# Region attention placed beside token normalising, patch projection beside the expansion

## The chip, the cores and the metric

One Trainium2 chip, eight of its cores. Every core runs the same program on the same batch up to the point where the images are shared out; the time is that of the slowest core in microseconds, the median over runs. It is read from a profile of one execution, on core 5, the slowest of that execution.

## What is computed

```python
# x: 32 images, 16 channels, 64x64. 4 windows of 32x32, each of 16 patches of 8x8x16 = 1024 numbers
fl = _ln(patches_of(x), pn_g, pn_b)
pw = _attn(fl, Wqk_p, PDH);  pv = _heads(fl @ Wv_p)
pf = einsum(pw, pv) + _dwconv(pv, conv_p_w, conv_p_b, PPW)
pf = _merge(pf) @ Wout_p                       # patch projection
pooled = x.mean over 4x4 pixels
ww = _attn(_ln(pl, pln_g, pln_b), Wqk_w, WDH)  # region attention, 4x4 windows per head
wfeat = diag_scaled of ww (at least 0.5) * pf, by head
xw = x as 4 windows of 16384 pixels
wv = _heads(_ln(xw, wn_g, wn_b) @ Wv_w)        # 16384 x 1024 weights
wf = _merge(nds of ww * wv + _dwconv(wv, conv_w_w, ...)) @ Wout_w   # expansion, 1024 x 16384
out = wfeat + wf, as image, + x
```

Behind it come a layer that predicts offsets and samples the image, and two residual convolution layers; they are not touched.

## The kernel before

All this is float32. Products that need few bits are split: a "coarse" part rounded to fp32r and a "fine" remainder, and three fp32r matmuls replace one of float32 (a float32 matmul of 512 columns is two instructions of TensorE in the profile).

- `normalize_tokens`: 16 tiles of 128 tokens x 1024. VectorE takes statistics and normalises, TensorE transposes eight 128x128 blocks, ScalarE applies gain and shift (`full`) and rounds to `coarse`, GpSimd subtracts to `fine`.
- `attend_patches`: projections and attention on the features that stay in SBUF, by head and chunk of 512 tokens; results go to `mixed` in DRAM.
- `project_patches`: 16 tiles of 128 tokens; each 48 fp32r matmuls with `Wout_p`, copied out to `patches` in DRAM. Beside it the window pixels are loaded (8 MB, they stay in SBUF) and measured, and pooled.
- `attend_windows`: 64 `Wqk_w` matmul instructions on the pooled rows, then the value loop of 32 groups. For each, ScalarE normalises 512 pixel columns, TensorE transposes them (L854), ScalarE applies gain and shift (L919) and TensorE multiplies by two 1 MB slots of `Wv_w` (L879), a ring of four. TensorE turns the next group before it multiplies the present one. The region scores and weights are worked out on VectorE underneath. At the end values are exchanged between partitions by small DMAs, mixed, and transposed into `wf_t`.
- `expand_windows`: 32 rows; each takes 2 MB of `Wout_w` (ring of four, two of them loaded beforehand), 16 matmul instructions (L1071), and VectorE adds `kept` times the patches read back from DRAM, and the pixels (L1085, L1101). Four lines at a time are stored to `attended`.

Each stage is a block of its own, with a barrier of all engines between. Nothing is scheduled by a planner: the order on an engine is the order in which the code is written, and each engine works it off strictly, with semaphore waits. A DMA queue issues in its engine's order too.

## Time and profile before

| | us |
|---|---|
| median of three runs | 3104.47 (2951.65 to 3115.6) |
| the profiled execution | 2937.21 |
| its span, core 5 | 2935.4 |
| spans of the eight cores | 2897.8 to 2935.4 |
| TensorE busy | 2619.4 (89%) |
| VectorE, ScalarE, GpSimd busy | 1465.3, 1372.3, 918.1 |
| bytes by DMA | 298.39 MB |

Busy times are sums over a stretch. The granted clock is a mean over it, in parts of TensorE's full speed (PEclk). The DMA share is the mean busy share of the core's 16 DMA engines.

### The profile page before, as it was taken

Reading aid. Unit: us, or ns where it says so; the run is one execution under the profiler, and the core shown is the slowest. Engines: PE = TensorE matmul, PEld = TensorE weight load, DVE = VectorE, ACT = ScalarE, POOL = GpSimd, SP = SyncE. Lnnn points to the kernel's source line nnn. Section 1 sums busy time; section 2 is a strip of 40 time slices with the busy share of each in tenths; the row PEclk is TensorE's granted clock in tenths of the full one; section 3 lists DMA queues with packets and bytes.
Section 4 is the critical chain, followed back from the end, with each engine's and each line's share of the span. In section 5 each row is a group of like instructions: output and inputs, shape, how many; then the busy total and the mean of one; then the engine's idle time right before and its main releaser. Section 6 shows DMA issues by size and latency. Waiting matters only on the chain. (4 is left out here: it accounts for less than half of the span.)

```text
span 2935.4 us, 52596 instructions; the slowest of 8 cores (2897.8 to 2935.4 us)
## 1 busy us (share of the span) xinstructions
PE 2619.4 (89%) x20368; PEld 1320.7 (45%) x20368; DVE 1465.3 (50%) x2439; ACT 1372.3 (47%) x1768; POOL 918.1 (31%) x1256
## 2 busy tenths in 40 slices
PE   3699999996998999799968349999999999999969
PEld 2588888884785444333422013333333333333322
DVE  8355555555340100222233246766666777777742
ACT  6322222222121333000002159999999999999930
POOL 3211111110200100000022146666666666666631
PEclk9999999997998999777868669999999999999989
DMA  3011111111635999899968920000000111111121
GB/s 116 27 36 37 37 37 36 37 65 54 208 129 145 298 288 288 233 311 283 305 159 182 150 80 24 26 26 26 25 26 27 35 34 34 33 33 36 37 55 46
DMA packets 171215, 298.39 MB, mean 102 GB/s; under 512 B 51172, under 2 KB 132088, under 8 KB 155064
## 3 DMA queue, kind: packets, MB, share of 16 engines
q1 hardware_dynamic: 131320, 185.74, 23.2%
q10 hardware_dynamic: 32480, 87.04, 10.4%
q0 software_dynamic: 7168, 22.26, 2.4%
q8 instruction: 163, 2.67, 0.4%
q14 instruction: 84, 0.69, 0.1%
HBM read 237.28 MB, written 53.50 MB: 99 GB/s over the span
## 5 line engine op out<-in xcount | busy, mean ns | idle before, releaser
L1787 ACT ACTIVATE smp_away<-smp_t 128x1024 int32<-128x1024 f32 (+1 forms) x1056 | 1008.3, 1012 | 74.7 <-PE smp_t L1696 56.1
L1798 DVE SCALAR_TENSOR_TENSOR smp_picked<-smp_away,smp_line 128x512 f32<-128x512 int32 x1024 | 658.0, 684 | 321.4 <-PE smp_line L1730 313.9
L1896 POOL TENSOR_SCALAR smp_near<-smp_away 128x512 f32<-128x512 int32 (+1 forms) x1056 | 671.0, 638 | 405.8 <-ACT smp_away L1787 382.0
L1730 PE MATMUL smp_line<-smp_near,ready_image 64*64 64x512 f32 (+1 forms) x4352 | 547.4, 577 | 9.4 <-DVE smp_picked L1798 8.3
L1692 PE MATMUL smp_t<-ready_coords,ready_spread 64*64 64x512 bf16 x2048 | 406.1, 390 | 38.1 <-PEq L37 36.3
L1696 PE MATMUL smp_t<-ready_coords,ready_spread 64*64 64x512 bf16 x2048 | 402.0, 390 | 0.0
L1751 PE MATMUL smp_value_ps<-smp_picked,ready_fold 128*32 128x256 f32 x4096 | 327.2, 391 | 0.8 <-DVE smp_picked L1798 0.8
L294 PE MATMUL att_proj<-feats_coarse,att_w_coarse 128*128 128x512 f32 x768 | 306.0, 398 | 17.0 <-POOL att_w_fine L480 17.0
L296 PE MATMUL att_proj<-feats_fine,att_w_coarse 128*128 128x512 f32 x768 | 300.2, 391 | 0.0
L295 PE MATMUL att_proj<-feats_coarse,att_w_fine 128*128 128x512 f32 x768 | 299.6, 390 | 0.0
L1692 PEld LDWEIGHTS smp_t<-ready_coords,ready_spread 64*64 64x64 bf16 x2048 | 112.9, 105 | 376.6 <-issue 187.4
L879 PE MATMUL win_v_ps<-win_slots,win_x_t 128*128 128x512 f32 x512 | 227.9, 599 | 3.1 <-ACT win_x_t L919 3.1
L447 DVE SCALAR_TENSOR_TENSOR att_conv<-att_v_pad,att_tap,att_conv 128x480 f32<-128x480 f32 (+1 forms) x256 | 215.1, 840 | 9.0
L1751 PEld LDWEIGHTS smp_value_ps<-smp_picked,ready_fold 128*32 128x32 f32 x4096 | 80.5, 108 | 288.4 <-issue 249.5
L1271 ACT ACTIVATE off_sign<-off_raw,off_bias 128x64 bf16<-128x64 f32 x8 | 2.5, 313 | 440.1 <-PE off_raw L1250 326.4
L1250 PE MATMUL off_raw<-off_x_in,off_band 128*32 128x512 f32 x768 | 97.5, 675 | 87.0 <-DMA off_x_in<-attended 87.0
L1344 POOL DMA_DIRECT2D off_own_rows<-in_own_rows_dram x1 | 0.6, 602 | 550.9 <-POOLq L37 550.9
L294 PEld LDWEIGHTS att_proj<-feats_coarse,att_w_coarse 128*128 128x128 f32 x768 | 144.9, 189 | 45.4 <-issue 17.4
L1730 PEld LDWEIGHTS smp_line<-smp_near,ready_image 64*64 64x64 f32 x4352 | 143.8, 131 | 40.0 <-DVE smp_picked L1798 33.1
L296 PEld LDWEIGHTS att_proj<-feats_fine,att_w_coarse 128*128 128x128 f32 x768 | 144.6, 188 | 31.3
L295 PEld LDWEIGHTS att_proj<-feats_coarse,att_w_fine 128*128 128x128 f32 x768 | 145.0, 189 | 28.4
L1071 PE MATMUL exp_acc<-window_w,window_mix 128*128 128x512 f32 x256 | 141.4, 722 | 15.3 <-DMA window_w<-in_Wout_w_dram 13.8
(202 smaller groups left out, 2731.6 us busy)
## 6 DMA issues: line engine op xcount, KB each, us to landing
win_slots<-in_Wv_w_dram SPq DMA_DIRECT2D x64, 1024.0 KB
exp_w<-in_Wout_w_dram ACTq DMA_DIRECT2D x16, 2048.0 KB
window_w<-in_Wout_w_dram ACTq DMA_DIRECT2D x14, 2048.0 KB
planes<-off_out ACTq DMA_DIRECT2D x8, 1536.0 KB, 19.2
ready_coords<-planes SPq DMA_DIRECT2D x256, 48.0 KB
attended<-exp_lines SPq DMA_DIRECT2D x16, 528.0 KB, 21.8
off_x_in<-attended SPq DMA_DIRECT2D x8, 1056.0 KB
ln_x<-in_tokens_dram SPq DMA_DIRECT2D x16, 512.0 KB
```

The costliest lines, as they stand in the source:

```text
L294: pe.matmul(proj[a][:], w_coarse[a][:, c, :], feats_coarse[:, c, x], start=c == 0, stop=False)
L295: pe.matmul(proj[a][:], w_fine[a][:, c, :], feats_coarse[:, c, x], start=False, stop=False)
L296: last = pe.matmul(proj[a][:], w_coarse[a][:, c, :], feats_fine[:, c, x], start=False, stop=c == KC - 1)
L447: link(dve.scalar_tensor_tensor(acc, src, tap[:, t:t + 1], acc, ALU.mult, ALU.add))
L879: last = pe.matmul(v_ps[j][:], x_t[n][:, c, :], slots[s][:, at:at + COLS], start=first and n == 0 and c == 0, stop=last_turn and n == BODY ...
L1692: pe.matmul(t[half * SIDE:(half + 1) * SIDE, 0, :], spread[0:XROW, 0, half * SIDE:(half + 1) * SIDE], pixels[0:XROW, at * n:(at + 1) * n], ...
L1696: last = pe.matmul(t[half * SIDE:(half + 1) * SIDE, 1, :], spread[XROW:FULL, 0, i * SIDE:(i + 1) * SIDE], pixels[XROW:FULL, k * n:(k + 1) ...
L1730: last = pe.matmul(line[half * SIDE:(half + 1) * SIDE, 0:n], image[slot][i * SIDE:(i + 1) * SIDE, :], rhs, start=True, stop=True)
L1751: last = pe.matmul(value_ps[r * QUARTER:(r + 1) * QUARTER, at], fold[:, row, :], picked[(2 * g + i) % (2 * GROUP)][:, e * HALF:(e + 1) * H ...
L1787: act.activation(away[step % AWAY_RING][:, :, 0:n], t_ps[s][:, :, 0:n], ACT.Abs, scale=ONE).then_inc(away_done, 1)
L1798: dve.scalar_tensor_tensor(to, by, ONE, line, ALU.subtract, ALU.mult).then_inc(picked_done, 1)
L1896: pool.tensor_scalar(near[w % X_RING][:, 0:n], away[step % AWAY_RING][:, 0, 0:n], -1.0 / ONE, 1.0, ALU.mult, ALU.add).then_inc(weight_done, 1)
```

## The change

`normalize_and_attend` takes the place of `normalize_tokens` and `attend_windows` and stands first, ahead of `attend_patches`. It first measures and pools the pixels in 16 parts (from a copy, `pool_pixels`, laid out so that one reduce gives a pooled number), finishing three token tiles among them. The mean and root of the 128 window rows are spread over partitions by two small matmuls (`spread`). Then 32 groups as before, but the pixels come already transposed from the host (`windows_t`), VectorE normalises them in place with two operations, and ScalarE applies gain and shift in place. The other 13 token tiles are worked off after the groups 1, 3, 5 to 25 (`TILE_AT`). The rings are of three slots for weights and pixels, two for tokens.

The second part, `expand_windows`, takes in `project_patches`: `Wout_p` is split there, for each of 16 token positions the 48 fp32r matmuls (`rows_of_patches`) put 128 tokens' patches in PSUM (`own_ps`), and VectorE uses them from there for two rows. `patches` in DRAM is gone, the pixels are loaded again, and lines are stored two at a time instead of four. `attend_patches` now writes its result in the order of token positions. Token and pixel layouts are made on the host.

```diff
+            for k in range(PARTS_):
+                since(sp, part_done, k + 1 - STAT_RING)
+                sp.dma_start(ring[:, k % STAT_RING, :], ins["pool_pixels"][:, k * PART:(k + 1) * PART]
+                             ).then_inc(part_loaded[k % STAT_RING], 16)
...
+            for k in range(QK_SLOTS):
+                since(sp, slot_used, k + 1 - RING)
+                sp.dma_start(slots[k % RING][:], ins["Wqk_w"][k * P:(k + 1) * P, :]).then_inc(slot_loaded[k % RING], 16)
...
+            for i in range(V_SLOTS):
+                k = QK_SLOTS + i
+                sp.wait_ge(slot_used, k + 1 - RING)
+                sp.dma_start(slots[k % RING][:], ins["Wv_w"][i]).then_inc(slot_loaded[k % RING], 16)
+                g = i // PER_GROUP + 1
+                if i % PER_GROUP == 0 and WX_RING <= g < GROUPS:
+                    assert k + 1 - RING >= QK_SLOTS + (g - WX_RING + 1) * PER_GROUP
+                    sp.dma_start(wx[g % WX_RING][:].rearrange("p c n -> p (c n)"), ins["windows_t"][g]
+                                 ).then_inc(wx_loaded[g % WX_RING], 16)
...
+            def turn_tile(n):
+                pe.wait_ge(xn_done, n + 1)
+                for half in range(HALVES):
+                    t = bank(tile_unit(n, half))
+                    for c in range(UNIT):
+                        k = half * UNIT + c
+                        last = pe.transpose(t[:, c, :], x[n % X_RING][:, k * P:(k + 1) * P], ident[:])
+                    last.then_inc(turned_done, 1)
...
+            def spread_rows():
+                pe.wait_ge(diag_done, 3)
+                t = bank(SPREAD_UNIT)
+                for a in range(2):
+                    last = pe.matmul(t[:, a, :], ones, diag[:, a, :], start=True, stop=True)
+                last.then_inc(turned_done, 1)
...
+            def project(g):
+                pe.wait_ge(wx_done, g + 1)
+                for c in range(UNIT):
+                    k = QK_SLOTS + g * PER_GROUP + c // 2
+                    if c % 2 == 0:
+                        pe.wait_ge(slot_loaded[k % RING], slot_loads(k) * 16)
+                    for j in range(DIM // COLS):
+                        at = c % 2 * DIM + j * COLS
+                        last = pe.matmul(v_ps[j][:], wx[g % WX_RING][:, c, :], slots[k % RING][:, at:at + COLS],
+                                         start=g == 0 and c == 0, stop=g == GROUPS - 1 and c == UNIT - 1)
+                    if c % 2:
+                        last.then_inc(slot_used, 1)
+            for n in range(HEAD):
+                turn_tile(n)
+            spread_rows()
+            for half in range(HALVES):
+                turn_pooled(half)
+            project_pooled()
+            for g in range(GROUPS):
+                project(g)
+                if g in TILE_AT:
+                    turn_tile(TILE_AT[g])
...
+            def scale_tile(n):
+                for half in range(HALVES):
+                    u, unit = n * HALVES + half, tile_unit(n, half)
+                    act.wait_ge(turned_done, unit + 1)
+                    since(act, fine_done, u - 1)
+                    for c in range(UNIT):
+                        k = half * UNIT + c
+                        last = act.activation(full[:, u % 2, c, :], turned[unit % 2][:, c, :], ACT.Identity,
+                                              bias=b_col[:, k:k + 1], scale=g_col[:, k:k + 1])
+                    last.then_inc(full_done, 1)
+                    act.wait_ge(full_done, u + 1)
+                    act.activation(coarse[:, half * UNIT:(half + 1) * UNIT, n * P:(n + 1) * P], full[:, u % 2], ACT.Copy
+                                   ).then_inc(coarse_done, 1)
+            def scale_group(g):
+                act.wait_ge(wx_normed, g + 1)
+                for c in range(UNIT):
+                    k = g * UNIT + c
+                    last = act.activation(wx[g % WX_RING][:, c, :], wx[g % WX_RING][:, c, :], ACT.Identity,
+                                          bias=win_b[:, k:k + 1], scale=win_g[:, k:k + 1])
+                last.then_inc(wx_done, 1)
...
+            for half in range(HALVES):
...
+            for g in range(GROUPS):
+                if g == 2:
+                    act.wait_ge(slot_used, QK_SLOTS)
+                    for j in range(SLOT // COLS):
+                        act.activation(qk[:, j * COLS:(j + 1) * COLS], qk_ps[j][:], ACT.Copy).then_inc(qk_copied, 1)
+                if g == PROB_AT:
+                    act.wait_ge(moved_done, 1)
+                    act.activation(prob[:], score[:], ACT.Exp, scale=SCALE).then_inc(prob_done, 1)
+                scale_group(g)
+                if g in TILE_AT:
+                    scale_tile(TILE_AT[g])
+                    if TILE_AT[g] + 1 < TILES:
+                        root(TILE_AT[g] + 1)
...
+            def finish(n):
+                s, t = n % 2, x[n % X_RING]
+                inverse_root(dve, var[s][:], std[s][:], rstd[s][:], work[s][:], std_done, chain, n)
+                dve.tensor_scalar(t[:], t[:], moments[s][:, 0:1], rstd[s][:, 0:1], ALU.subtract, ALU.mult).then_inc(xn_done, 1)
...
+            def measure_part(k):
+                s, per, pools = k % STAT_RING, PART // COLS, PART // POOL ** 2
+                dve.wait_ge(part_loaded[s], (k // STAT_RING + 1) * 16)
+                for c in range(per):
+                    dve.bn_stats(win_stats[:, k * per + c, :], ring[:, s, c * COLS:(c + 1) * COLS])
+                dve.tensor_reduce(pooled[:, k * pools:(k + 1) * pools], ring[:, s, :].rearrange("p (a c) -> p a c", c=POOL ** 2),
+                                  AX.X, ALU.add).then_inc(part_done, 1)
...
+            def normalize_group(g):
+                s = g % WX_RING
+                dve.wait_ge(wx_loaded[s], (g // WX_RING + 1) * 16)
+                dve.tensor_tensor(wx[s][:], wx[s][:], spread[:, 0, :].unsqueeze(1).broadcast_to([P, UNIT, P]), ALU.mult
+                                  ).then_inc(wx_scaled, 1)
+                dve.wait_ge(wx_scaled, g + 1)
+                dve.tensor_tensor(wx[s][:], wx[s][:], spread[:, 1, :].unsqueeze(1).broadcast_to([P, UNIT, P]), ALU.add
+                                  ).then_inc(wx_normed, 1)
...
+            dve.wait_ge(spread_ready, 1)
+            for g in range(GROUPS):
+                normalize_group(g)
+                if g in TILE_AT:
+                    finish(TILE_AT[g])
+                    if TILE_AT[g] + 1 < TILES:
+                        measure(TILE_AT[g] + 1)
+                if g == SCORE_AT:
+                    score_windows()
+                if g == SHARE_AT:
+                    share_out()
+                if g == COEF_AT:
+                    weigh_values()
...
+                inner = conv[:].rearrange("p (b g c) -> p b g c", b=WIN, c=GP)[:, :, :, 0:GRID]
+                dve.tensor_tensor(result[s][:].rearrange("p (g c b) -> p b g c", g=GRID, c=GRID),
+                                  mix_ps[:].rearrange("p (b g c) -> p b g c", b=WIN, c=GRID), inner, ALU.add
+                                  ).then_inc(result_done, 1)
...
+            def load_row(n):
+                since(sp, acc_done, n + 1 - RING)
+                sp.dma_start(w[n % RING][:].rearrange("p h n -> p (h n)"), w_rows[n]).then_inc(row_loaded[n % RING], 16)
+            def load_tokens(k):
+                since(sp, x_split, k * TOGETHER)
+                for j in range(WINS):
+                    at = (j * SEQ_LEN + k * TOGETHER) * BATCH
+                    sp.dma_start(x[:, :, j, :], mixed[:, :, at:at + TOGETHER * BATCH].rearrange("h d n -> d h n")
+                                 ).then_inc(x_loaded, 16)
+            load_row(0)
+            load_tokens(0)
+            load_row(1)
...
+            load_row(2)
+            for n in range(RING, ROWS):
+                k, at = divmod(n, PER_TOKEN * TOGETHER)
+                if k and at == 1:
+                    load_tokens(k)
+                load_row(n)
...
+            def load_pixels(t):
+                since(pool, base_done, (t - 1) * PER_TOKEN)
+                pool.dma_start(pix[t % 2][:], pixels[:, t * PER_TOKEN * ROW:(t + 1) * PER_TOKEN * ROW]
+                               ).then_inc(pix_loaded[t % 2], 16)
...
+            def rows_of_windows(t):
+                for n in range(t * PER_TOKEN, (t + 1) * PER_TOKEN):
+                    pe.wait_ge(row_loaded[n % RING], (n // RING + 1) * 16)
+                    since(pe, line_done, n - ACCS + 1)
+                    for h in range(HEADS):
+                        last = pe.matmul(acc[n % ACCS][:], wf_t[:, h, :], w[n % RING][:, h, :], start=h == 0, stop=h == HEADS - 1)
+                    last.then_inc(acc_done, 1)
...
+            def rows_of_patches(t):
+                s = t % 2
+                pe.wait_ge(x_split, t + 1)
+                since(pe, base_done, (t - 1) * PER_TOKEN)
+                for j in range(HALVES):
+                    for h in range(HEADS):
+                        if t == 0 and j == 0:
+                            pe.wait_ge(w_split, h + 1)
+                        cols = slice(j * COLS, (j + 1) * COLS)
+                        pe.matmul(own_ps[s][j][:], x_coarse[s][:, h, :], w_coarse[:, h, cols], start=h == 0, stop=False)
+                        pe.matmul(own_ps[s][j][:], x_fine[s][:, h, :], w_coarse[:, h, cols], start=False, stop=False)
+                        last = pe.matmul(own_ps[s][j][:], x_coarse[s][:, h, :], w_fine[:, h, cols],
+                                         start=False, stop=h == HEADS - 1)
+                    last.then_inc(own_done, 1)
+            rows_of_windows(0)
+            rows_of_windows(1)
+            rows_of_patches(0)
+            for t in range(1, SEQ_LEN):
+                rows_of_patches(t)
+                if t + 1 < SEQ_LEN:
+                    rows_of_windows(t + 1)
...
+            def coarse_x(t):
+                act.wait_ge(x_loaded, (t // TOGETHER + 1) * 16 * WINS)
+                since(act, own_done, (t - 1) * HALVES)
+                at = t % TOGETHER * BATCH
+                act.activation(x_coarse[t % 2][:].rearrange("p h (j b) -> p h j b", j=WINS), x[:, :, :, at:at + BATCH], ACT.Copy
+                               ).then_inc(x_coarse_done, 1)
+            def store_lines(n):
+                phase, g, _ = place(n)
+                act.wait_ge(line_done, n + 1)
+                for bottom in range(2):
+                    at, first = phase % 2 * HALF + bottom * BATCH, g - (PAIRED - 1) + bottom * (ROWS // PHASES)
+                    act.dma_start(attended[:, phase, :, first:first + PAIRED, :], lines[phase // 2][at:at + BATCH]
+                                  ).then_inc(lines_stored[phase], 16)
...
+            for t in range(SEQ_LEN):
+                if t + 1 < SEQ_LEN:
+                    coarse_x(t + 1)
+                for n in range(t * PER_TOKEN, (t + 1) * PER_TOKEN):
+                    if place(n)[2] == PAIRED - 1:
+                        store_lines(n)
+            for r in range(PHASES):
...
+            def fine_x(t):
+                dve.wait_ge(x_coarse_done, t + 1)
+                at = t % TOGETHER * BATCH
+                dve.tensor_tensor(x_fine[t % 2][:].rearrange("p h (j b) -> p h j b", j=WINS), x[:, :, :, at:at + BATCH],
+                                  x_coarse[t % 2][:].bitcast(F32).rearrange("p h (j b) -> p h j b", j=WINS), ALU.subtract
+                                  ).then_inc(x_split, 1)
...
```

On ScalarE, before, in the normalisation: a token tile with nothing else between, one tile a time, `ln_full` the scaled tile.

```order
L172 ACTIVATE ln_std<-ln_var 128x1 x2
L183 ACTIVATE ln_full<-ln_turned,ln_b_col,ln_g_col 128x128 x8
L187 ACTIVATE feats_coarse<-ln_full 128x8x128
L172 ACTIVATE ln_std<-ln_var 128x1
L183 ACTIVATE ln_full<-ln_turned,ln_b_col,ln_g_col 128x128 x8
L187 ACTIVATE feats_coarse<-ln_full 128x8x128
```

And on ScalarE, before, in the value loop of the region attention (`win_xn` normalised pixels, `win_x_t` their transposed and scaled form).

```order
L936 ACTIVATE win_qk<-win_qk_ps 128x512 x4
L919 ACTIVATE win_x_t<-win_turned,window_b_col,window_g_col 128x128 x4
L912 ACTIVATE win_xn<-window_pixels,window_offset,window_rstd 128x512
L919 ACTIVATE win_x_t<-win_turned,window_b_col,window_g_col 128x128 x4
L912 ACTIVATE win_xn<-window_pixels,window_offset,window_rstd 128x512
```

On ScalarE, now, from the second pair of groups on (`fr_wx` the pixels of a group, `fr_full` half a token tile).

```order
L410 ACTIVATE fr_qk<-fr_qk_ps 128x512 x4
L381 ACTIVATE fr_wx<-fr_wx,fr_win_b,fr_win_g 128x128 x8
L370 ACTIVATE fr_full<-fr_turned,fr_b_col,fr_g_col 128x128 x4
L374 ACTIVATE feats_coarse<-fr_full 128x4x128
L370 ACTIVATE fr_full<-fr_turned,fr_b_col,fr_g_col 128x128 x4
L374 ACTIVATE feats_coarse<-fr_full 128x4x128
L360 ACTIVATE fr_std<-fr_var 128x1
L381 ACTIVATE fr_wx<-fr_wx,fr_win_b,fr_win_g 128x128 x8
```

The tile's ten activations and the root now stand between the scaling of an odd group and that of the next even one.

On TensorE, before, in the value loop (one row here is half the instructions that run, since a float32 matmul is two).

```order
L879 MATMUL win_v_ps<-win_slots,win_x_t 128x512 x8
L854 MATMUL win_turned<-window_ident,win_xn 128x128 x4
L879 MATMUL win_v_ps<-win_slots,win_x_t 128x512 x8
L854 MATMUL win_turned<-window_ident,win_xn 128x128 x4
L879 MATMUL win_v_ps<-win_slots,win_x_t 128x512 x8
```

Now, at the same place:

```order
L322 MATMUL fr_v_ps<-fr_slots,fr_wx 128x512 x16
L286 MATMUL fr_turned<-fr_ident,fr_x 128x128 x8
L322 MATMUL fr_v_ps<-fr_slots,fr_wx 128x512 x16
L286 MATMUL fr_turned<-fr_ident,fr_x 128x128 x8
L322 MATMUL fr_v_ps<-fr_slots,fr_wx 128x512 x16
```

The four transposes of pixels per group went; the eight of a token tile came in after every second group.

## Rows read from the trace of the kernel before

**Rows 1.** Busy time of each engine by stage, core 5: start:end, length, PE, PEld, DVE, ACT, POOL, clock, DMA, GB/s.
```profile
0.00:94.00 94.00, 31.47 (x128) 25.10 (x128) 69.98 (x160) 65.79 (x161) 37.76 (x20) 1.00 0.28 90
104.00:701.00 597.00, 587.87 (x3712) 484.91 (x3712) 344.83 (x640) 120.94 (x215) 72.27 (x55) 0.99 0.11 37
715.00:907.00 192.00, 183.04 (x768) 147.69 (x768) 75.06 (x76) 41.27 (x55) 19.64 (x38) 0.96 0.47 151
959.00:1195.00 236.00, 235.71 (x632) 109.99 (x632) 15.98 (x19) 69.24 (x157) 6.90 (x15) 0.99 0.97 292
1219.00:1508.00 289.00, 272.59 (x512) 114.25 (x511) 68.00 (x96) 0.00 (x0) 0.00 (x0) 0.80 0.90 273
1508.00:2935.00 1427.00, 1269.61 (x14528) 420.05 (x14528) 878.00 (x1436) 1058.08 (x1152) 774.04 (x1120) 0.94 0.23 52
```

**Rows 2.** Last token tiles in order of time (start, us, engine, line).
```profile
85.12 1.97 PE L163 MATMUL ln_turned<-ln_ident,ln_xn 128*128 128x128 f32 x8 [2.09 <-DVE ln_xn L151]
...
87.13 2.90 ACT L183 ACTIVATE ln_full<-ln_turned,ln_b_col,ln_g_col 128x128 f32<-128x128 f32 x8
90.05 1.06 ACT L187 ACTIVATE feats_coarse<-ln_full 128x1024 fp32r<-128x1024 f32 x1
91.19 2.34 POOL L194 TENSOR_TENSOR feats_fine<-ln_full,feats_coarse 128x1024 fp32r<-128x1024 f32 x1 [1.72 <-ACT feats_coarse L187]
```

**Rows 3.** Groups of VectorE, 700 to 1218 us: busy us, mean ns.
```profile
L675 DVE BATCH_NORM_STATS2 out_stats<-window_pixels 128x6 f32<-128x512 f32 x32 | 19.7, 679 | 0.0
...
L676 DVE TENSOR_REDUCE out_row_sums<-window_pixels 128x512 f32<-128x2048 f32 x8 | 18.2, 2269 | 0.0
```

**Rows 4.** ScalarE at 917 us and TensorE around its wait at 935, by time.
```profile
917.01 1.50 ACT L919 ACTIVATE win_x_t<-win_turned,window_pool_b,window_pool_g 128x128 f32<-128x128 f32 x4 [0.50 <-PE win_turned L854]
...
935.18 0.60 PE L854 MATMUL win_turned<-window_ident,win_xn 128*128 128x128 f32 x4
...
938.93 16.82 PE L867 MATMUL win_qk_ps<-win_slots,win_x_t 128*128 128x512 f32 x32 [3.15 <-DMA win_slots<-in_Wqk_w_dram]
...
945.29 0.19 PEld L867 LDWEIGHTS win_qk_ps<-win_slots,win_x_t 128*128 128x128 f32 x1 [0.24 <-issue]
...
945.72 0.19 PEld L867 LDWEIGHTS win_qk_ps<-win_slots,win_x_t 128*128 128x128 f32 x1 [0.24 <-issue]
```

**Rows 5.** The region tail in order of time.
```profile
1195.40 1.09 ACT L949 ACTIVATE win_values<-win_v_ps 128x512 f32<-128x512 f32 x2 [12.17 <-PE win_v_ps L879]
...
1217.17 0.60 ACT L953 ACTIVATE window_mix<-win_turned 128x512 f32<-128x512 f32 x1 [0.26 <-PE win_turned L903]
```

**Rows 6.** The last matmuls of the patch projection.
```profile
905.99 0.39 PE L616 MATMUL out_acc<-out_w_coarse,out_x_coarse 128*128 128x512 f32 x1
...
906.45 0.40 PE L618 MATMUL out_acc<-out_w_fine,out_x_coarse 128*128 128x512 f32 x1
```

**Rows 7.** Seams: patch attention's last result, projection's first load, the last line.
```profile
699.94 0.69 DVE L452 TENSOR_TENSOR att_result<-att_mix_ps,att_conv 128x512 f32<-128x512 f32 x1
...
707.21 0.38 SPq L578 DMA_DIRECT2D out_x<-mixed  x1
...
1505.38 1.39 DVE L1101 TENSOR_TENSOR exp_lines<-exp_acc,exp_base 64x512 f32<-64x512 f32 x2 [7.00 <-PE exp_acc L1071]
```

**Rows 8.** DMA, the value loop from 940 to 1195, then the expansion's issues.
```profile
DMA packets 10540, 74.70 MB, mean 293 GB/s; under 512 B 1344, under 2 KB 1344, under 8 KB 1856
...
exp_w<-in_Wout_w_dram ACTq DMA_DIRECT2D x16, 2048.0 KB
...
attended<-exp_lines SPq DMA_DIRECT2D x16, 528.0 KB, 21.8
```

**Rows 9.** Stretches by their clock: 939 on core 5, 1231 on core 5, 1231 on core 2.
```profile
939.00:944.00 5.00, 5.00 (x6) 2.09 (x7) 0.00 (x0) 0.00 (x0) 0.00 (x0) 0.50 1.04 311
...
1231.00:1260.00 29.00, 27.87 (x54) 11.63 (x53) 7.22 (x11) 0.00 (x0) 0.00 (x0) 0.81 1.01 302
...
1231.00:1260.00 29.00, 26.46 (x61) 10.96 (x59) 8.44 (x13) 0.00 (x0) 0.00 (x0) 1.00 1.02 327
```

914 lines of the change are left out of this document (355 added, 559 removed).

## The prediction

> **What bounds the kernel now.** I read the busy time by stage first [rows 1]. The span falls into a token normalisation (to 93.5 us), patch attention (104 to 700.6), patch projection (707 to 907), region attention (907 to 1218), expansion (1218 to 1507) and the rest, 1427 us, which the change leaves alone. Then the order of time at each seam, and the DMA view.
>
> Normalisation leaves TensorE idle two thirds of the time and the DMA share is 0.28; it goes at the pace of a chain through all engines. The region loop (959 to 1195) has TensorE busy throughout, 235.7 of 236 us, at DMA share 0.97 and 292 GB/s: both limits are reached together. The tail (1195 to 1218) is a chain of copies and small transfers. Expansion moves 67 MB of weights, 8.4 MB of patches and 8.4 MB of results; at 273 GB/s and a DMA share of 0.90 [rows 1, 8]; TensorE is busy 273 of its 289 us too, but at a granted clock of 0.80, so that at full clock transfers alone would set its pace. Projection is TensorE's: 183 of 192 us.
>
> So the change can win where a stage is bound by transfers and another by TensorE, if they overlap; and it loses where new work stands in a chain on the TensorE path.
>
> **Landmarks before.** Normalisation ends at 91.19 + 2.34 = 93.5 [rows 2]. The last projection matmul ends at 906.85, the region mix is copied at 1217.8 and the last line is done at 1506.8 [rows 5 to 7]. Old front = 93.5 + (1217.8 - 906.85) = 404.4 us. Old back, from the first load after patch attention (707.2) to the last line without the region part: 199.6 + 289.0 = 488.6. The seams between (10.6 and 6.6 us) and patch attention (104.1 to 700.6) stay; its result write becomes strided, and since VectorE is busy there 345 of 597 us [rows 1], I cost that at nothing; if the 32 writes of 0.69 us doubled and nothing covered them it would be 22 us.
>
> **The new front.** VectorE opens. Sixteen parts need each two BN_STATS and a reduce of 1024 columns: 2 x 0.64 + 2.27/2 = 2.42 us (32 took 19.7, and half of a reduce of 2048 [rows 3]), 38.8 in all. Three token tiles are finished and measured among them, 10.8 (VectorE's 70 busy us over the old 16 tiles are 4.4 each with waits in them [rows 1]; I take 3.6). The first tile's load and statistics take 5.9, the closing chain (aggregate 1.0, scale 0.7, two BN_STATS 1.3, root and offset, the diagonals) about 5.6: 61 us. Normalising, turning and copying the pooled rows takes ScalarE 1.5 + 3.0 and TensorE about 1: 5.6. The 64 matmuls of the query and key projection at 0.429 [rows 4] are 27.5, with 3.0 for a slow start (below): the value loop begins at 97.
>
> The loop has 32 groups of 16 matmuls: 6.87 us each at 0.429. The pixel transposes and the pixel normalising of ScalarE are gone; VectorE does two 512-column operations instead, about 1.4 us, and ScalarE scales in place: 1.5 us, as four activations of 128 columns took [rows 4]. What matters is the order at an odd group. TensorE does the group, then turns a token tile. ScalarE scales that same tile, and only then the next group's pixels; TensorE cannot begin the next group before. That chain, from the first transpose: 0.60 for the first four transposes [rows 4], ScalarE's two halves of 1.5 + 0.60 each with small gaps, 4.3 (before: 2.90 + 1.06 in one [rows 2]), the root 0.2, scaling the group 1.5, and the step to TensorE 0.06: 6.7 us. TensorE's own transposes are some 1.1 of it, so it idles 5.6 us. Before, a wait of 3.15 us was enough for the granted clock to stand at 0.50, its lower level of 1.2 GHz against 2.4 [rows 9], and the 32 matmuls behind it took 16.82 us instead of 13.7 [rows 4]. That is 3.0 us after each wait. A pair of groups costs 13.7 + 6.7 + 3.0 = 23.4 us; there are 13: 304. The other six groups run at the transfers' pace, 2.36 MB each at 293 GB/s [rows 8]: 48. The query and key copy (2.1), two table loads (2.6) and an exponential stand once in ScalarE's row: 5. The tail is the old one, from 0.6 before the copy at 1195.40 to 1217.8: 23.0 [rows 5]; one more 1024-column addition (1.22) replaces the 2048-column one. Its loads are the same.
>
> New front = 97 + 304 + 48 + 5 + 23 = 477, against 404.4: **+73**. Transfers do not set it: a pair moves 5.24 MB, 17.9 us at 293 GB/s, below 23.4. The lost overlap is the point: the normalising was meant to vanish under the weights, and 13 x 9.7 us of it comes back as round trips.
>
> **The new back.** TensorE's work is 768 matmuls at 0.2285 (905.99 to 906.45 is two of them) [rows 6] = 175.5, and 512 at 0.429 = 219.7: 395 us. Transfers are 67.1 MB of rows, 8.4 of pixels, 8.4 of mixed heads, 2.1 of projection weights and 8.9 written: 95 MB, 324 us at 293. So TensorE bounds the middle: a token position takes 11.0 + 13.7 = 24.7 us and moves 5.8 MB, 19.8 us. A row's buffer is refilled while two rows and a projection run, again 24.7 us, enough for the 2.1 MB behind another 2.1. The start is bound by transfers: the queue must bring four rows, the first tokens, half the projection weights, besides pixels and zeros, 14 MB or 48 us, before the first projection; with landing and the fourth row, 56. Then 175.5 + 28 x 6.87 = 368, and 2 for the last line: 426 against 488.6, **-63**. VectorE has 1.2 + 2 x 0.75 + 4 x 0.70 = 5.5 of every 24.7 us, hidden. ScalarE now issues stores of two lines each, in rows of 528 bytes, half the old length; were they to take twice the 21.8 us to land [rows 8], the 8-row distance to the buffer's reuse (about 99 us) still covers them.
>
> **The clock in the back.** On core 5 the expansion ran at a granted clock of 0.81 in 1231 to 1260, core 2 at 1.00 in the same stretch with the same loads [rows 9]: 54 matmuls in 27.87 busy us, 0.52 apart. Before, this hid behind transfers; now TensorE is the bound. Nothing of it: 0. All of the back at 0.81: 395 x (1/0.81 - 1) = +93. Projection showed none of it. If only the expansion's matmuls had it, 220 x (1/0.81 - 1) = 52; since core 2 escaped, I take half, **+26**.
>
> The Trainium skill's page "TensorE: Matmul & The Clock Gate", Part 1, says a peak-current limiter takes a whole die to 13/16 of 2.4 GHz once a third core on it runs dense matmuls, and holds it. The trace's 0.81 agrees in size; but patch attention kept 0.99 for 597 us on core 5 [rows 1], so its condition is not the whole one here. By the rule the back would be at 0.81 throughout, which is the first rival below.
>
> **Sum.** 73 - 63 + 26 = +36 on the profiled execution's 2937.2 us (span 2935.4): 2973. The three runs shown have a median of 3104.5, 5.7% above it; the same difference on that would be 3140. The sum can't say at which level the next runs lie, so my range reaches up to there nearly.
>
> **Rivals.**
> *Slower: the back at 0.81 throughout.* 2937 + 73 - 63 + 93 = 3040. For it: dense matmuls with no transfer wait for 370 us. Against: patch attention is as dense, at full clock. It decides once more than some 250 us of the back are slowed (2996 is passed).
> *Slower: the three-slot ring starves.* If each of the 13 restarts also waits for one transfer of 1 MB (3.6 us), +47: 3020. Against: the slots fill in the idle time.
> *The round trip costs little,* because ScalarE's tile work slips beside the group's matmuls: the loop goes at 82.3 MB / 293 = 281 us instead of 352: 2902, and 2876 with a full clock in the back. For it: ScalarE is busy only 69 of 236 us in the old loop [rows 1]. Against: the order itself; a tile's transposes stand behind the group's matmuls.
> *The clock does not fall in the 5.6 us waits:* 13 x 3.0 less, 2934. Against: [rows 4].
>
> **Chances.** My forecast 0.50, with its own range 2945 to 3000 (the clock term 0 to 52); back slowed throughout 0.17; cheap round trip 0.13; no fall 0.10; starving ring 0.10. A difference of 2%, 59 us, is about what a measurement of this kernel tells from none. Faster by it needs a cheap round trip and a full clock: 0.08. Slower by it, above 2996: the two slower rivals and the upper part of mine, 0.40. Within: 0.52. The range is 2890 (two faster rivals) to 3130.
>
> **What would show it.** Right: in the loop TensorE idles 5 to 6 us after each of 13 tiles, released by ScalarE's scaling of pixels, with matmuls twice as far apart behind it; the front ends near 477 us; in the back TensorE is above 95% busy from the second token on, with a DMA share near 0.8, about 426 us at a clock of 1.00. Wrong: a front near 405, a DMA share near 1 in its loop, or waits for weights in the back.

## The result and the profile after

| | before | after |
|---|---|---|
| median, us | 3028.32 (4 runs, 2951.65 to 3115.6) | 3000.96 (4 runs, 2979.02 to 3151.23) |
| the profiled execution | 2937.21 | 2999.37 |
| its span | 2935.4 (core 5) | 2997.6 (core 7) |

The changed kernel takes 1.0166 times as long as the one before, with a 95% interval of 1.0101 to 1.0231. In some executions of either kernel a whole die runs at a lower clock and the time is some per cent longer; the ratios here leave those out, the medians of the table do not. It is slower by 1.7%, about 49 us. The profiled executions differ by 62.2 us, against +36 forecast.

The same stages as in [rows 1], on core 7 of the changed kernel. Columns: start:end, length, busy us and count of PE, PEld, DVE, ACT and POOL, granted clock, DMA share, GB/s. The head, the value loop with its 13 tiles, its last groups, patch attention, the start of the last stage, and the rest of that stage:

```profile
0.00:103.40 103.40, 38.79 (x100) 19.96 (x101) 59.65 (x113) 22.38 (x55) 10.61 (x15) 1.00 0.71 213
116.00:433.00 317.00, 240.08 (x504) 106.61 (x503) 93.50 (x183) 101.97 (x257) 46.06 (x53) 0.76 0.64 212
433.00:481.00 48.00, 44.73 (x86) 18.60 (x84) 8.69 (x10) 6.05 (x14) 0.00 (x0) 0.81 0.70 216
519.00:1115.00 596.00, 579.49 (x3689) 477.99 (x3687) 358.18 (x640) 120.14 (x215) 67.91 (x53) 0.99 0.11 37
1123.00:1177.00 54.00, 29.80 (x51) 12.35 (x52) 9.53 (x8) 8.15 (x8) 0.00 (x0) 0.68 0.97 266
1177.00:1560.00 383.00, 383.00 (x1179) 234.89 (x1178) 81.04 (x104) 14.81 (x14) 7.58 (x14) 0.93 0.78 204
```

The loop that had TensorE busy 235.7 of 236 us at DMA share 0.97 now has it busy 240 of 317 us at 0.64: both limits have been left. The last stage is TensorE's without a gap. How often and for what TensorE waited between 103 and 480 us (us in total, times, longest), and its group of value matmuls (count, shortest/median/longest ns, first and last start):

```profile
PE fr_v_ps L322 <- ACT fr_wx L381: 75.9, 13, 7.5
PE fr_v_ps L322 <- DMA fr_slots<-in_Wv_w_dram: 1.0, 1, 1.0
```
```profile
L322 PE MATMUL fr_v_ps<-fr_slots,fr_wx x512: 592/698/1222, 103.5 to 477.0; 128*128 128x512 f32 x171
```

Thirteen waits for ScalarE's scaling of pixels, 5.8 us each, and one of 1.0 us for weights. One of the thirteen in order of time (start, length, engine, line):

```profile
151.35 19.05 PE L322 MATMUL fr_v_ps<-fr_slots,fr_wx 128*128 128x512 f32 x32 [5.45 <-ACT fr_wx L381]
170.22 1.23 PE L286 MATMUL fr_turned<-fr_ident,fr_x 128*128 128x128 f32 x8
```
```profile
170.96 1.51 ACT L370 ACTIVATE fr_full<-fr_turned,fr_b_col,fr_g_col 128x128 f32<-128x128 f32 x4 [18.12 <-PE fr_turned L286]
172.50 0.63 ACT L374 ACTIVATE feats_coarse<-fr_full 128x512 fp32r<-128x512 f32 x1
173.04 1.50 ACT L370 ACTIVATE fr_full<-fr_turned,fr_b_col,fr_g_col 128x128 f32<-128x128 f32 x4
174.56 0.63 ACT L374 ACTIVATE feats_coarse<-fr_full 128x512 fp32r<-128x512 f32 x1
175.10 0.19 ACT L360 ACTIVATE fr_std<-fr_var 128x1 f32<-128x1 f32 x1
175.19 3.18 ACT L381 ACTIVATE fr_wx<-fr_wx,fr_win_b,fr_win_g 128x128 f32<-128x128 f32 x8
```

This is the forecast chain, step for step: 0.74 us after the first transpose ScalarE begins, needs 4.1 for the tile, 0.2 for the root and 1.5 for the first of the two groups in the last row; TensorE starts at 176.89. ScalarE had been idle for 18.12 us before it.

The start of the last stage (which queue or engine issues or works, and what TensorE waited for):

```profile
1107.32 1.02 DVE L815 TENSOR_TENSOR att_result<-att_mix_ps,att_conv 128x512 f32<-128x512 f32 x1
...
1114.93 0.33 SPq L924 DMA_DIRECT2D exp_w<-in_Wout_w_dram  x1
...
1115.31 25.45 SPq L931 DMA_DIRECT2D exp_x<-mixed  x4
...
1127.32 9.78 PE L976 MATMUL exp_acc<-exp_w,window_mix 128*128 128x512 f32 x16 [25.15 <-DMA exp_w<-in_Wout_w_dram]
...
1140.80 1.64 SPq L924 DMA_DIRECT2D exp_w<-in_Wout_w_dram  x1
...
1153.51 8.78 PE L976 MATMUL exp_acc<-exp_w,window_mix 128*128 128x512 f32 x16 [16.41 <-DMA exp_w<-in_Wout_w_dram]
...
1183.50 0.92 PE L989 MATMUL exp_own<-exp_w_coarse,exp_x_coarse 128*128 128x512 f32 x1
```

The first projection matmul comes 1183.5 - 1114.9 = 68.6 us after the first load; the last of 64 lines starts at 1575.5 and takes 0.69.

| part, core 7 after | forecast | measured |
|---|---|---|
| head, to the first value matmul | 97 | 103.4 |
| value loop (304 + 48 + 5), 103.4 to 477.4 | 357 | 374.0 |
| its tail, to the copied region mix (498.6 and 499.4, each 0.6 long) | 23 | 22.6 |
| front, against 404.4 | +73 | +95.6 |
| seam, and patch attention to 1108.3 | 0 | +1.2 |
| back, 1114.9 to 1576.2 = 461.3, with the clock term, against 488.6 | -37 | -27.3 |
| the rest, 1421.4 against 1428.6 | 0 | -7.2 |
| sum | +36 | +62.3 |

### The profile page after: what moved, and what is told of

It is laid out like the page before. It is cut to its first block and busy times, and to the rows that moved or that the text cites. A ratio compares the mean times of both kernels' runs of the same rounds, so it can differ in the third digit from the quotient of the medians.

```text
span 2997.6 us, 52333 instructions; the slowest of 8 cores (2966.0 to 2997.6 us)
## 1 busy us (share of the span) xinstructions
PE 2615.8 (87%) x20244; PEld 1311.9 (44%) x20244; DVE 1506.4 (50%) x2515; ACT 1338.2 (45%) x1721; POOL 917.4 (31%) x1265
## 3 DMA queue, kind: packets, MB, share of 16 engines
q1 hardware_dynamic: 130232, 239.93, 27.3%
## 5 line engine op out<-in xcount | busy, mean ns | idle before, releaser
L1646 PE MATMUL smp_t<-ready_coords,ready_spread 64*64 64x512 bf16 x2048 | 406.0, 390 | 36.6 <-PEq L37 34.8
L322 PE MATMUL fr_v_ps<-fr_slots,fr_wx 128*128 128x512 f32 x512 | 284.4, 725 | 76.9 <-ACT fr_wx L381 75.9
L657 PE MATMUL att_proj<-feats_coarse,att_w_coarse 128*128 128x512 f32 x768 | 306.1, 399 | 11.6 <-POOL att_w_fine L844 11.6
L976 PE MATMUL exp_acc<-exp_w,window_mix 128*128 128x512 f32 x512 | 243.8, 638 | 45.0 <-DMA exp_w<-in_Wout_w_dram 45.0
L322 PEld LDWEIGHTS fr_v_ps<-fr_slots,fr_wx 128*128 128x128 f32 x512 | 117.3, 232 | 234.8 <-issue 152.8
L1010 ACT ACTIVATE exp_x_coarse<-exp_x 128x1024 fp32r<-128x1024 f32 x16 | 16.9, 1057 | 378.5 <-PE exp_own L991 178.2
L976 PEld LDWEIGHTS exp_acc<-exp_w,window_mix 128*128 128x128 f32 x512 | 104.2, 204 | 175.4 <-issue 127.2
L1053 DVE SCALAR_TENSOR_TENSOR exp_base<-exp_own,window_kept,exp_pix 128x512 f32<-128x512 f32 x32 | 24.0, 751 | 299.8 <-PE exp_own L991 299.8
L370 ACT ACTIVATE fr_full<-fr_turned,fr_b_col,fr_g_col 128x128 f32<-128x128 f32 x128 | 48.1, 457 | 276.6 <-PE fr_turned L286 276.6
```

The lines of the kernel that those rows point to most:

```text
L322: last = pe.matmul(v_ps[j][:], wx[g % WX_RING][:, c, :], slots[k % RING][:, at:at + COLS], start=g == 0 and c == 0, stop=g == GROUPS - 1 a ...
L657: pe.matmul(proj[a][:], w_coarse[a][:, c, :], feats_coarse[:, c, x], start=c == 0, stop=False)
L976: last = pe.matmul(acc[n % ACCS][:], wf_t[:, h, :], w[n % RING][:, h, :], start=h == 0, stop=h == HEADS - 1)
L1646: pe.matmul(t[half * SIDE:(half + 1) * SIDE, 0, :], spread[0:XROW, 0, half * SIDE:(half + 1) * SIDE], pixels[0:XROW, at * n:(at + 1) * n], ...
```

## The experiments

Each kernel is the changed one with the edit shown. The theory under test is that of the prediction: 13 round trips from TensorE through ScalarE, each with a slow restart, hold up the value loop. The main rival is that the transfers with their three slots do, and that the waits for ScalarE only show it.

**1. ScalarE's tile work put one group later.**

```diff
-                if g in TILE_AT:
-                    scale_tile(TILE_AT[g])
-                    if TILE_AT[g] + 1 < TILES:
-                        root(TILE_AT[g] + 1)
+                if g - 1 in TILE_AT:
+                    scale_tile(TILE_AT[g - 1])
+                    if TILE_AT[g - 1] + 1 < TILES:
+                        root(TILE_AT[g - 1] + 1)
```

> One edit to the changed kernel: ScalarE scales a token tile one group later, behind the next group's pixels. Theory (the round trip ScalarE owes TensorE at 13 places is what the front lost): the 5.45 us waits go, the value loop falls from 374 us to between 281 (transfers, 82.3 MB at 293 GB/s) and 300, and the kernel is 75 to 95 us faster than the changed one, so about 40 us faster than the one before. Rival (the ring of three slots cannot keep up): TensorE then waits for the weight slots instead, the loop stays above 340 us and the gain is under 35 us.

Measured: 0.9827 of the kernel before (0.9741 to 0.9914). TensorE's waits and its value matmuls on core 0:

```profile
PE fr_v_ps L322 <- ACT fr_wx L381: 25.1, 8, 11.6
PE fr_v_ps L322 <- DMA fr_slots<-in_Wv_w_dram: 12.7, 10, 3.4
```
```profile
L322 PE MATMUL fr_v_ps<-fr_slots,fr_wx x512: 592/592/1222, 101.2 to 383.9; 128*128 128x512 f32 x171
```

With the same instructions in another order, the loop takes 283 us (292 on core 7, where the granted clock was 0.81 for 142 us), and ten short waits for weights appear, 12.7 us in all; eight waits for ScalarE remain, 25.1 us, one of them of 11.6. The rival that the slots starve the loop falls. Not all of the way down from 374 us is the order's doing: at a full clock the changed kernel's loop takes 342 to 347 (experiments 3 and 4), so the order is worth some 60 us and the rest was the clock. The times agree: experiment 3's kernel, with the changed kernel's loop, ran on the same chip in 2930 to 2936 us, this one in 2882 to 2889; with the 10 us that experiment 3 saves in the last stage that makes about 58, less than the 75 to 95 expected.

**2. Needless matmuls in the waits.** Eighteen matmuls of 128 columns (two records each) into a bank nobody reads follow the transposes of the last twelve tiles.

```diff
+                    if g > 2:
+                        pe.wait_ge(qk_copied, SLOT // COLS)
+                        for _ in range(FILL):
+                            pe.matmul(qk_ps[0][:, 0:P], ident[:], ident[:], start=True, stop=True)
```

> The changed kernel, with 18 needless float32 matmuls of 128 columns behind each of the last 12 token tiles' transposes, so that TensorE is not idle while ScalarE works. Theory (each of these waits also costs a slow restart of some 3 us by the clock): the granted clock no longer goes to 0.50 in the value loop, a pair of groups takes some 22 us instead of 25.5, and the kernel gains 12 x 2.5 to 3 = 30 to 36 us. Rival (the restart costs nothing beyond the wait, or the higher activity brings the clock of 0.81 more often): no gain, or a loss of up to 10 us.

Measured: 1.0010 (0.9959 to 1.0060). Two of the waits on core 0, in order of time:

```profile
259.33 14.00 PE L323 MATMUL fr_v_ps<-fr_slots,fr_wx 128*128 128x512 f32 x32 [1.49 <-ACT fr_wx L386]
273.17 1.04 PE L287 MATMUL fr_turned<-fr_ident,fr_x 128*128 128x128 f32 x8
274.04 4.18 PE L341 MATMUL fr_qk_ps<-fr_ident 128*128 128x128 f32 x36
279.71 14.00 PE L323 MATMUL fr_v_ps<-fr_slots,fr_wx 128*128 128x512 f32 x32 [1.48 <-ACT fr_wx L386]
```

The round trip is as long as it was, but TensorE works through most of it. Eleven times 32 matmuls follow such a wait: in nine of them they take 14.00 us behind 1.5 us of idle time, in two 15.70 behind 2.9 and 3.0. In experiment 4 below, on a core at full clock without this edit, the same eleven take 15.50 to 17.02 us, 16.4 in the mean. The slow restart is thus a cost of its own, 1.5 to 3.0 us, on average 2.4 (forecast 3.0). The loop on core 0 lasts 320.5 us against 344.0 in the next experiment's kernel, which was timed on the same chip with this loop unchanged: 23.5 us gained, less than the 30 to 36 expected. The distance from 1.0166 to 1.0010, some 46 us, is twice that; this loop had no 0.81 on any core, so part of it is likely the clock again. The rest of the trip stays to be paid.

**3. Projection weights ahead of the weight rows.** The last stage's own start, with the value loop left as it is.

```diff
-            load_row(0)
             load_tokens(0)
-            load_row(1)
             for h in range(W_RING, HEADS):
...
-            load_row(2)
+            for n in range(RING):
+                load_row(n)
...
-                if k and at == 1:
+                if k and at == 0:
...
-            rows_of_windows(0)
-            rows_of_windows(1)
             rows_of_patches(0)
             for t in range(1, SEQ_LEN):
+                rows_of_windows(t - 1)
                 rows_of_patches(t)
-                if t + 1 < SEQ_LEN:
-                    rows_of_windows(t + 1)
+            rows_of_windows(SEQ_LEN - 1)
```

> The changed kernel with the back's order turned: the first tokens and the projection weights are loaded before the first row, and TensorE does the patches of a token position before its two rows. Theory (the start of the back, 68 us before the first projection against 56 reckoned, waits for 14 MB where 4.2 MB would do): the first projection matmul comes some 25 us after the first load, the back shortens by 15 to 25 us. Rival (the transfers are only moved: TensorE waits for rows 0 to 5 instead): under 6 us.

Measured: 1.0007 (0.9958 to 1.0056). First and last start of the projection matmuls on core 0, whose last stage begins at 1084.4 and ends at 1509.7:

```profile
L988 PE MATMUL exp_own<-exp_w_coarse,exp_x_coarse x256: 388/390/794, 1108.9 to 1493.7; 128*128 128x512 f32 x128
```

The projection begins 24.5 us after the first load instead of 60 to 70, and what follows takes 400.8 us, which is TensorE's 395 and five more. The stage lasts 424 to 428 us on the eight cores, against 431 to 439 in the kernels without this edit, on every core whose clock did not go to 0.81 in it. So the order of the start is worth some 10 us, less than the 15 to 25 expected. The rest of the difference between 1.0007 and 1.0166 can't be the edit's: it does not touch the loop, which in this execution ran at full clock, 343 to 347 us.

**4. The changed kernel once more.** Timed on another chip, with the next three kernels.

> The changed kernel, nothing altered, beside the kernel before and the next three on one chip. It gives their common base: a ratio to the kernel before near 1.017 as first measured, if chips differ in level only. If the granted clock in the value loop is again 0.81 between the restarts on all cores, the loop takes about 374 us and the ratio stays near 1.017; if it is 1.00 there, as it was in the kernel that only moved the weights of the patch projection forward, the loop takes about 345 us and the ratio falls to about 1.007.

Measured: 1.0168 (1.0130 to 1.0205), the same as at first. In this execution the loop's clock differed between cores: 0.81 stood between the restarts on cores 4 and 5 in the first half of the loop, on 6 and 7 in most of it, on 0 to 3 not at all. Core 0, then core 7, from 116 to 440 us:

```profile
116.00:440.00 324.00, 247.31 (x567) 111.02 (x568) 100.41 (x191) 105.34 (x266) 46.64 (x53) 0.88 0.72 236
...
116.00:440.00 324.00, 246.99 (x518) 109.81 (x517) 92.13 (x183) 101.58 (x257) 46.54 (x53) 0.77 0.65 212
```

The value matmuls with their waits, the same two cores (count, busy us, mean ns, idle before and for what):

```profile
L322 PE MATMUL fr_v_ps<-fr_slots,fr_wx 128*128 128x512 f32 x512 | 255.0, 661 | 77.5 <-ACT fr_wx L381 76.3 <-DMA fr_slots<-in_Wv_w_dram 0.8
...
L322 PE MATMUL fr_v_ps<-fr_slots,fr_wx 128*128 128x512 f32 x512 | 284.4, 725 | 77.5 <-ACT fr_wx L381 75.6 <-DMA fr_slots<-in_Wv_w_dram 1.9
```

Idle time is the same, 77.5 us, and the 512 records take 255.0 us on one and 284.4 on the other: 29 us by the clock alone. The spans of cores 0 and 1, without 0.81 anywhere, are 2933.2 and 2941.5 us, that of core 7 2975.0. Three of the eleven pairs of groups on core 0, the shortest and the longest among them:

```profile
168.76 16.88 PE L322 MATMUL fr_v_ps<-fr_slots,fr_wx 128*128 128x512 f32 x32 [5.50 <-ACT fr_wx L381]
185.48 1.04 PE L286 MATMUL fr_turned<-fr_ident,fr_x 128*128 128x128 f32 x8
...
263.70 15.50 PE L322 MATMUL fr_v_ps<-fr_slots,fr_wx 128*128 128x512 f32 x32 [5.51 <-ACT fr_wx L381]
...
376.70 17.02 PE L322 MATMUL fr_v_ps<-fr_slots,fr_wx 128*128 128x512 f32 x32 [5.50 <-ACT fr_wx L381]
```

**5. TensorE turns the tile ahead of the group.** The same cure from the other side.

```diff
-                project(g)
                 if g in TILE_AT:
                     turn_tile(TILE_AT[g])
+                project(g)
```

> TensorE turns the token tile ahead of the group's matmuls instead of behind them; ScalarE's row is as in the changed kernel. Round trip theory: ScalarE scales the tile (4.3 us) and the next group's pixels (1.5 us) beside the 6.87 us of matmuls, so the 5.4 us waits go, and the slow restarts with them: loop 283 to 295 us instead of 345 to 374, total 75 to 85 us below the changed kernel, as when ScalarE's work was moved instead. Rival (ScalarE's late order helped by something else, as a lighter load on VectorE or fewer tiles at once): the loop stays above 330 us. A loss here: TensorE would now wait for VectorE's finished tile ahead of the group; if that tile is late, the wait stands at these 13 places, 1 to 2 us each.

The first timing gave no ratio. The second, on another chip:

> The tile turned ahead of the group's matmuls again, timed in more rounds: its quickest run was 2872.7 and its profiled one 2914.2, in which cores 6 and 7 had a granted clock of 0.81 for 162 us of the last stage. Round trip theory: 0.970 to 0.985 of the kernel before. If the clock of 0.81 in the last stage comes in nearly every run, 0.985 to 0.995.

Measured: 0.9809 (0.9757 to 0.9861). Core 0: the loop from 116 to 366 us, and TensorE's waits in it.

```profile
116.00:366.00 250.00, 226.03 (x572) 99.72 (x571) 95.75 (x193) 103.80 (x258) 47.89 (x53) 0.97 0.93 311
```
```profile
PE fr_v_ps L322 <- DMA fr_slots<-in_Wv_w_dram: 12.4, 17, 3.9
PE fr_v_ps L322 <- ACT fr_wx L381: 11.1, 2, 10.6
```

The loop takes 264 to 267 us on all cores, shorter than the 283 to 295 expected. Now the transfers set it, at 311 GB/s and DMA share 0.93. Seventeen short waits for weights have replaced eleven of the thirteen for ScalarE. In the first timing's profile, cores 6 and 7 ran the last stage at a clock of 0.81 for 162 us and took 462 to 465 us for it, the other cores 434 to 439; so this edit does not remove the loss of about 25 us in the back, which comes in some executions and not in others.

**6. A longer round trip.** ScalarE scales each tile of the loop once more, into a buffer of its own.

```diff
+        spare = sb("spare", [P, UNIT, P])
...
+                    for c in range(UNIT if n >= HEAD else 0):
+                        act.activation(spare[:, c, :], turned[unit % 2][:, c, :], ACT.Identity,
+                                       bias=b_col[:, c:c + 1], scale=g_col[:, c:c + 1])
```

> ScalarE scales each of the 13 tiles in the loop a second time into a buffer that nobody reads (needless work: eight activations of 128 columns, 3.0 us per tile). Round trip theory: every one of the 13 waits grows by 3.0 us, from 5.4 to 8.4, and the loop by 39 us against the changed kernel of the same clock. Rival (the transfers or the three slots set the loop's pace): ScalarE has 60% of the loop idle, so the loop grows by less than 10 us.

It gave no ratio; its quickest runs took 3010.3 and 3013.3 us, those of experiment 4 on that chip 2963.9 and 2976.7. The trace shows what the edit did. TensorE's waits on core 7, from 103 to 480 us:

```profile
PE fr_v_ps L323 <- ACT fr_wx L385: 112.2, 13, 10.3
PE fr_v_ps L323 <- DMA fr_slots<-in_Wv_w_dram: 1.6, 2, 1.4
```

In experiment 4 core 7 waited 75.6 us in 13 waits: here it is 36.6 more, 2.8 each, and its loop went from 374.1 to 410.4 us, 36.3 longer (39 expected). ScalarE was idle for more than half of the loop, and yet each microsecond put into its part of the chain reached the loop's end.

**7. The mixed heads loaded by GpSimd's queue.**

```diff
-            load_tokens(0)
...
-                if k and at == 1:
-                    load_tokens(k)
...
+            def load_tokens(k):
+                since(pool, x_split, k * TOGETHER)
...
+            load_tokens(0)
             for t in range(2):
                 load_pixels(t)
...
+                if t % TOGETHER == 0:
+                    load_tokens(t // TOGETHER)
```

> The loads of the mixed heads (four transfers of 512-byte rows per four token positions) are issued by GpSimd's queue, not by SyncE's, whose four issues took 25.4 us at the start of the last stage while the second weight row stood behind them. Queue theory: the second weight row comes some 15 to 20 us earlier, the first projection matmul about 10 us earlier (58 instead of 68.6 us after the first load), and the stage is 8 to 12 us shorter. Byte theory (the DMA share is 0.97 there, all is moved at 266 GB/s and the 14 MB are needed before the first projection anyway): the first projection starts within 3 us of where it did, and the time doesn't move.

Again there is no ratio (quickest 2977.9 and 2980.9). By time, core 7, whose stage begins at 1104.3, and what SyncE's queue waited for there (us in total, times, longest):

```profile
1104.76 3.55 POOL L950 DMA_DIRECT2D exp_x<-mixed  x4 [6.22 <-POOLq L37]
...
1106.67 36.48 SPq L931 DMA_DIRECT2D w_ring<-in_Wout_p_dram  x4
...
1126.40 7.13 PE L976 MATMUL exp_acc<-exp_w,window_mix 128*128 128x512 f32 x16 [0.88 <-DMA exp_w<-in_Wout_w_dram]
...
1155.35 16.83 PE L976 MATMUL exp_acc<-exp_w,window_mix 128*128 128x512 f32 x32 [21.81 <-DMA exp_w<-in_Wout_w_dram]
...
1171.61 0.79 PE L989 MATMUL exp_own<-exp_w_coarse,exp_x_coarse 128*128 128x512 f32 x1
```
```profile
SPq L931 <- DVE exp_w_fine L1075: 36.7, 4, 33.5
```

The second row is there almost at once, and the third and fourth are as much later: the first projection matmul comes at 67.3 us (67.5 on this core in experiment 4), 61.5 to 67.8 over the cores (64.7 to 69.9 there), and the stage is no shorter (432 to 439). The 36.48 us of the second line are mostly one wait. Two of the four loads went out by 1108.1; the third stood for 33.5 us until VectorE had split earlier projection weights, which stood behind ScalarE's rounding of the first tokens, and those landed at 1138.2. The rows behind went out at 1143.2. From 1138 to 1143 the DMA share is 0.37, before and after it 0.91 or more. So the queue theory falls, and the byte theory holds but for these 5 us: what counts is how much must land before the first projection, and in which order.

**8. The sharing undone.** All 16 tiles are worked off in the head, one behind each part of the pooling pixels; the values that hang on their number move with them.

```diff
-        HEAD_AT = (4, 9, 14)
+        HEAD_AT = tuple(range(PARTS_))
```

> The sharing undone: all 16 token tiles are normalised in the head, one behind each part of the pooling pixels, and the value loop has none; the rest is the changed kernel. Round trip theory: each of the 13 tiles adds 3.6 to 5.8 us to the head (now 103), and the loop, without waits, runs at the transfers' pace, 265 to 285 us: the value loop ends at 103 + 61 + 275 = 439 us or up to 30 us earlier or later, so at or below the changed kernel's 444 to 481, and 50 us above the kernel with the turned order (370 to 383). That would say that the sharing, as it was ordered, gave nothing. Rival (the sharing saves what it was made to save, and the loop is slow for another reason): the loop stays above 330 us and the whole is 40 us or more slower than the changed kernel.

No ratio (quickest 2943.1 and 2947.8 us; the kernel before took 2916.1 to 2944.9 there). Core 0, head and loop:

```profile
0.00:199.00 199.00, 65.15 (x204) 40.60 (x204) 103.76 (x229) 77.92 (x198) 49.15 (x52) 1.00 0.45 141
199.00:448.00 249.00, 230.83 (x512) 96.33 (x512) 55.74 (x77) 52.58 (x126) 7.79 (x16) 0.97 0.94 303
```

The head grew by 96 us, more than the 47 to 75 expected, and the loop fell to 235 to 249, below the 265 expected. No core had 0.81 here. The loop ends at 432 to 448; that of the changed kernel ends at 441 to 451 at full clock (experiment 3, cores 0 to 3 of experiment 4) and at up to 482 with 0.81 in it. As it was ordered, then, sharing gained nothing over doing the tiles ahead; ordered as in experiment 5 it ends at 363 to 371, 68 to 79 us earlier core by core.

**9. Both repairs.** Experiments 1 and 3 in one, then 5 and 3 in one.

> Both edits, the late tile and the patches first. If the two stages are independent, the gains add: 90 to 120 us below the changed kernel, 2880 to 2910 us, below the kernel before. If the clock of 0.81 follows from denser work, part of it is given back, 30 us or more less than the sum of the two single gains.

> Both repairs in one: the tile turned ahead of the group's matmuls, and the projection weights with the first patch projection ahead of the weight rows in the last stage. If the two add, as the last stage was 10 us shorter with the second alone: 8 to 12 us below the kernel with the first alone, 0.967 to 0.982 of the kernel before. If the first stage's better overlap takes back the second (its transfers start sooner and collide), no difference between the two.

> Both repairs in one again (the tile turned ahead of the group's matmuls; projection weights ahead of the weight rows), since its first timing gave too few undisturbed pairs for a ratio. From its two quickest runs, 2856.7 and 2857.1, against 2921 for the kernel before on that chip: 0.978 (0.970 to 0.983). If a granted clock of 0.81 falls on the last stage of some cores, up to 0.99.

The first gave no ratio (quickest 2875.0 and 2877.6), nor did the first timing of the second (2856.7 and 2857.1, where experiment 5 alone had 2864.1 and 2867.7 on that chip: 7 to 11 us). The second, timed again, takes 0.9735 of the kernel before (0.9647 to 0.9823): it beats both kernels. Core 0, from its first projection matmul on, with TensorE busy 397 of 403 us:

```profile
1026.00:1429.00 403.00, 397.08 (x1279) 242.48 (x1277) 92.13 (x117) 19.34 (x19) 7.58 (x14) 0.99 0.80 224
```

## Why the prediction was right or wrong

Its verdict was wrong: no difference was the likeliest, at 0.52, and the kernel is slower by 1.7%. The step that failed is the clock term: the sum had 0.81 in the back alone, +26, and nothing for it in the value loop, where it cost 29 to 31 us. The mechanism of the loop, the round trips, was right, and so was the sign. The forecast ratio 2973 / 2937.2 = 1.012 lies in the measured interval; but I took 2% for what a measurement of this kernel can tell, and put a forecast of +1.2% under no difference. The interval came out at 0.65% to either side. That the total came as near as it did is in part luck: the loop's shape was put 10 to 15 us too long, which hid up to half of what the clock took there. And the clock decides the verdict: cores 0 and 1 in experiment 4, without 0.81, needed 2933.2 and 2941.5 us, where the kernel before ran on that chip in 2919.7 to 2934.0. By the slower of the two and the median of those, 2926.8, the kernel would be about 0.5% slower at full clock; that is an estimate from two cores of one execution. The terms:

- **Region loop, round trips.** Shown. 13 waits of 5.8 us (forecast 5.6), released by ScalarE's scaling; taken away by reordering either engine (experiments 1 and 5), lengthened one for one (6). Slow restart 1.5 to 3.0 us, 2.4 in the mean (forecast 3.0; experiment 2). At full clock the loop came to 342 to 347 us on the cores that had it, 10 to 15 less than my 357: the six groups without a tile took TensorE's 6.87 us each, 41 us, as weights had run up meanwhile, not 48 + 5.
- **The clock.** The step that failed. I placed the whole term in the back: "If only the expansion's matmuls had it, 220 x (1/0.81 - 1) = 52; since core 2 escaped, I take half, **+26**". The back did get it: core 7 took 392.7 us from the first projection on, core 5 took 370.9 (forecast 370), a difference of 22. That this is near 26 is luck: it was 0.81 for some 156 us of all the matmuls there, on two cores, not half of the expansion's. But the loop had 0.81 between its restarts too, on all eight cores in the first profile, and that cost 29 to 31 us which the sum had nowhere (experiment 4: 284.4 - 255.0 busy us; 374.1 against 343.3 us of loop). [rows 1] has 0.99 for the loop before, and no row I read spoke for 0.81 there. Why it came there stays open.
- **Start of the back.** "14 MB or 48 us ... with landing and the fourth row, 56": 68.6 on core 7. The transfers went at 266 GB/s, not 293, the first row landed 12 us after its issue, and TensorE's three waits for weight rows came to 45 us, the end of patch attention included. Experiment 7 shows that SyncE's queue is not to blame for it, experiment 3 that another order of loads and matmuls brings 10 us.
- **The head.** 97 against 103.4. VectorE begins to close the statistics at 64.40, forecast 55.4 (61 less the closing chain's 5.6), and the matmuls start at 73.42, forecast 66.6; they took 30.2 (forecast 30.5). No experiment was made on it.

```profile
64.40 1.02 DVE L471 BATCH_NORM_AGGREGATE fr_win_moments<-fr_win_stats 128x2 f32<-128x192 f32 x1
...
73.42 30.22 PE L310 MATMUL fr_qk_ps<-fr_slots,fr_qk 128*128 128x512 f32 x64 [0.75 <-ACT fr_qk L403]
```

- **Seams, attention, tail.** As forecast, within 1.2 us. The strided result write takes 1.02 us instead of 0.69 and is covered.
- **The rest** was 7.2 us shorter in this pair of executions, of which the code gives no account.

The rivals: the starving ring was not there (1.0 us for weights in the whole loop); the cheap round trip is what the loop becomes once an order is turned, 264 to 292 us, so its price of 281 was about right and its condition was not met (the range began at 2890, above the 2876 that this rival had at a full clock); the clock did fall in the waits. A back at 0.81 throughout was seen in no profile: where it came, in three of thirteen, it lasted 156 to 162 us, on two cores.

The Trainium skill's page "TensorE: Matmul & The Clock Gate", Part 1, says that a peak-current limiter takes a whole die to 13/16 of the full clock once a third core on it runs dense matmuls, and holds it while the load lasts. The trace agrees in part: in the first half of the loop of experiment 4 the cores 4 to 7, one die, stood at 0.81 together and cores 0 to 3 did not. It disagrees in the last stage of the first profile, where cores 6 and 7 had 0.81 and cores 4 and 5 of the same die 1.00 under the same load, and where 0.81 ended after some 160 us though the load went on; and in patch attention, at 0.99 for 596 us on core 7. Core 5, then core 7, in the first profile, in the last stage:

```profile
1177.00:1560.00 383.00, 377.45 (x1242) 233.79 (x1240) 85.26 (x110) 14.82 (x14) 7.58 (x14) 1.00 0.78 210
...
1190.00:1310.00 120.00, 120.00 (x338) 74.06 (x337) 27.43 (x35) 5.29 (x5) 2.75 (x5) 0.81 0.72 174
```

## What to carry to other kernels

Work slipped under a transfer-bound loop is free only if no engine's program order makes it a round trip: put the consumer's part behind the work that the loop needs next, or the producer's part ahead of it. The engine in the chain may be idle for more than half the time and still set the pace; read the waits by number and releaser, and move either order by one step. When TensorE comes to bound a stage, its clock becomes a term of the time there, and a wait can cost more than its length: here each of 5.5 to 7 us had 2.4 us of slow matmuls behind it.
